# Contracting 128 partitions, the last 32 of them zeros, in the qkv, fc1, query and projection products

## The chip, the cores and the metric

The kernel runs on one Trainium2 chip, on all 8 of its NeuronCores, which lie on two dies of four. Each core has the engines TensorE (PE in the views), VectorE (DVE), ScalarE (ACT), GpSimd (POOL) and SyncE (SP), which issues the transfers. The 32 images are split over the cores, four to each, and the cores exchange nothing. The metric is the device time of the slowest core, in microseconds (us). Before the change it is 389.17 us, the median of 3 runs from 387.04 to 390.96.

## What is computed

Each image has 96 channels and 56 x 56 places. First x gets a group norm, a position term, a circular convolution along the height with one filter of 56 taps per channel, and a residual. Then comes a block of attention without a softmax, beside a small MLP:

```python
x = x + _L0_conv_ref(_gn(x), L0_conv_weight, L0_conv_bias, L0_conv_meta_pe)
# second half, on xs = tokens of _gn(x), C = 96, HIDDEN = 384, 8 heads of 12
xn = (xs - mu) / jnp.sqrt(var + EPS) * ln_g + ln_b
mid = jax.nn.silu(xn @ fc1_w + fc1_b) @ fc2_w + fc2_b
q, k, v = split(xs @ qkv_w)            # per head
q = q / jnp.linalg.norm(q, axis=-1, keepdims=True)
k = k / jnp.linalg.norm(k, axis=-1, keepdims=True)
attn = jnp.einsum('bhld,bhle->bhde', k, v)
o = 0.5 * v + 1.0 / math.pi * jnp.einsum('bhld,bhde->bhle', q, attn)
o = o / jnp.linalg.norm(o, axis=-1, keepdims=True)
x = x + (o + mid) @ proj_w + proj_b
```

## The kernel before

The kernel is written engine by engine, with semaphores between the engines; the order on each engine is the order of its code, and nothing is scheduled by a tool. Channels lie on partitions, so most tiles are 96 partitions high.

**Opening** (the first 85 us or so). The images are loaded, their group norm is taken, they are turned so that the height lies on partitions (`conv_fwd`, L612), convolved channel by channel (`conv`, L633), and turned back (`conv_back`, L645). The list `OPENING` sets the order, the same for every engine. Between these steps TensorE runs *idle* products, `keep_clock` at L560: 128 partitions of zeros by 512 columns in bf16, whose results nobody reads.

The group norm of image 0 is a short chain over the engines: DVE's statistics, two products with `group_avg`, DVE's `gn_ve` (L936), the reciprocal root on POOL (`gn_rstd`, L1371, which is the first thing that POOL does in this program), and DVE's shift (L942). Scaling, turning and convolving image 0 all wait for it.

**Tiles.** Then 28 tiles of 448 places (7 an image, four chunks of 112 tokens each) go through a pipeline of `NT` slots. In slot s TensorE works on several tiles at once, by fixed lags: tile s to tokens (L665) and back to channels (L674), qkv and fc1 of tile s-1, fc2 and the sum k*v (`attend`, L699) of tile s-2, the query product (L726) nine slots late, and the projection (`proj`, L772) one later. At each image's last tile `fold_queries` (L708) folds the sum k*v with the query weights into `w_qa`; it is here, at an image's boundary, that TensorE's order has DVE and ACT in between. The query products of the last image are all done at the end, one behind the other, in the tail.

qkv, fc1 and fc2 are split products: each operand is written as an upper and a lower part in float32r, and three products (L679, L680, L681) add up in PSUM. Query, projection and attend are plain float32 products, which the trace shows as two passes each. Per tile that makes 12 products of qkv (4 chunks x 3), 9 of fc1 (3 x 3) and 9 of fc2, 8 passes of query and 2 of proj.

**Which products contract how much.** The contraction of qkv, fc1, query and proj is over the 96 channels: their operands `w_qkv_hi/lo`, `w_1_hi/lo`, `w_qa`, `w_p`, `xn`, `xn_hi/lo` and `oT` are 96 partitions high. fc2 contracts the hidden units in three lots of 128 partitions, so it fills all 128. attend, the turn to channels and the turn of the output contract the 112 tokens of a chunk.

In the views' lines the operand form reads *partitions contracted \* columns of the stationary operand*, then the moving operand's shape: `96*128 96x448` contracts 96 partitions. Two names are shortened there: `w_hi`, `w_lo` are `w_1_hi`, `w_1_lo`, and `first` and `shared` are the tiles that hold `kv`, `v_q`, `o_sb` and `o_hat`.

Of the kernel before, what the change touches and what calls it, by code (L numbers as in the profile page):

```python
# [30 lines left out]
F32 = mybir.dt.float32  # L31
# [13 lines left out]
HIDDEN = 4 * C  # L45
# [192 lines left out]
def build(nc, x, circ_d, pe_d, consts, qkv_w, proj_w, vecs_d, fc1_w, fc1_b, fc2_w, out):  # L238
# [3 lines left out]
    with ExitStack() as ctx:  # L242
        def sb(name, shape, dt=F32):
            return ctx.enter_context(nc.sbuf_tensor(name, shape, dt))
# [4 lines left out]
        def sem(name):  # L249
            return ctx.enter_context(nc.semaphore(name))  # L250
# [10 lines left out]
        v_q, o_sb, o_hat = shared[0:TOK, 0:VQ_RING], shared[0:TOK, VQ_RING:VQ_RING + O_RING], shared[0:TOK, VQ_RING + O_RING:]  # L261
        pe_c = sb("pe_c", [C, S])
        pe_s = sb("pe_s", [C, B, S])
        w_qkv_hi, w_qkv_lo = sb("w_qkv_hi", [C, 3 * C], F32R), sb("w_qkv_lo", [C, 3 * C], F32R)
        w_1_hi, w_1_lo = sb("w_1_hi", [C, HIDDEN], F32R), sb("w_1_lo", [C, HIDDEN], F32R)
        w_qT = sb("w_qT", [C, C])
        w_2p_hi, w_2p_lo = sb("w_2p_hi", [128, HM, C], F32R), sb("w_2p_lo", [128, HM, C], F32R)
        w_p = sb("w_p", [C, C])
        vecs = sb("vecs", [C, 5])
        b_1 = sb("b_1", [128, HM])  # L270
        b_2 = sb("b_2", [C, 1])
# [14 lines left out]
        w_1 = xs[:, 0, 0:HIDDEN]  # L286
        w_qkv = xs[:, 1, 0:3 * C]
        xn_t = sb("xn_t", [TOK, CH * C])
        xn = sb("xn", [C, XN_RING, TILE])
        xn_hi, xn_lo = sb("xn_hi", [C, SPLIT_RING, TILE], F32R), sb("xn_lo", [C, SPLIT_RING, TILE], F32R)  # L290
        k_hat = sb("k_hat", [TOK, CH * C])
        a_acc = sb("a_acc", [C, C])
        a_bd = sb("a_bd", [C, C])
        w_qa = sb("w_qa", [C, 2, C])
        hid = sb("hid", [128, HM, TILE])
        hid_hi, hid_lo = sb("hid_hi", [128, HM, TILE], F32R), sb("hid_lo", [128, HM, TILE], F32R)
        o_sq = sb("o_sq", [TOK, SQ_RING, CH * C])
        oT = sb("oT", [C, OT_RING, TILE])


        ln_st = sb("ln_st", [TOK, CH, 6])
# [35 lines left out]

        s_ident, s_vecs, s_const, s_circ = sem("s_ident"), sem("s_vecs"), sem("s_const"), [sem("s_circ0"), sem("s_circ1")]
        s_setup_pe, s_setup_dve, s_setup_act, s_setup_pool = [sem(f"s_setup_{e}") for e in ("pe", "dve", "act", "pool")]
        s_memset = sem("s_memset")  # L340
        s_load0 = [sem(f"s_load0_{p}") for p in range(len(PIECES))]
        s_load = [None] + [sem(f"s_load{i}") for i in range(1, B)]
        s_store = sem("s_store")
# [56 lines left out]
        def image(n):  # L400
            return n // TPI
# [64 lines left out]
        def query_bank(n):  # L466
            if n >= TAIL:
                return TAIL_QUERY_BANKS[n - TAIL]
            return p_out if qa_slot(n) < NT else p_conv
# [6 lines left out]
        def proj_bank(n):  # L476
            if n >= TAIL:
                return TAIL_PROJ_BANKS[(n - TAIL) % len(TAIL_PROJ_BANKS)]
            return p_out if qa_slot(n) < NT - 1 else p_qkv1

        def by_scalar(n):

            return n in FINISHED_BY_SCALAR
# [36 lines left out]
        @block.sync  # L520
        def _(sp):
            weights = [(hid[0:C, 1, 0:HIDDEN], fc1_w),
                       (hid[:, 0, 0:HM * C].rearrange("p (m c) -> p m c", m=HM), fc2_w.rearrange("(m p) c -> p m c", p=128)),
                       (w_qkv, qkv_w), (w_p[:], proj_w), (b_1[:], fc1_b)]
            for p, (first, end) in enumerate(PIECES):
                part = slice(TILE * first, TILE * end)
                sp.dma_start(x1[:, 0, part], x_d[0, :, part]).then_inc(s_load0[p], 16)
                if p == 1:
                    sp.dma_start(const[:], consts).then_inc(s_ident, 16)
            for dst, src in [(vecs[:], vecs_d), (pe_c[:], pe_d)]:  # L530
                sp.dma_start(dst, src).then_inc(s_vecs, 16)
            for dst, src in weights:
                sp.dma_start(dst, src).then_inc(s_const, 16)
            sp.dma_start(x1[:, 1, :], x_d[1]).then_inc(s_load[1], 16)
            sp.dma_start(x1[:, 2, :], x_d[2]).then_inc(s_load[2], 16)
            for r, col in enumerate(COLUMNS):
                sp.dma_start(circ[col:col + S], circ_d).then_inc(s_circ[r], 16)
            for i in range(3, B):
                sp.dma_start(x1[:, i, :], x_d[i]).then_inc(s_load[i], 16)

            stores = 0
            for n in range(NT):

                if n % TPI == TPI - 1 and image(n) < B - 1:
                    sp.wait_ge(s_fin, n + 1)
                    sp.dma_start(out_d[image(n)], x1[:, image(n), :]).then_inc(s_store, 16)
                    stores += 1
                elif image(n) == B - 1:
                    sp.wait_ge(*finished(n))
                    sp.dma_start(out_d[B - 1, :, cols(n)], x1[:, B - 1, cols(n)]).then_inc(s_store, 16)  # L550
                    stores += 1
            sp.wait_ge(s_store, 16 * stores)
# [3 lines left out]
        def _(pe):  # L556
# [97 lines left out]
            def to_tokens(n):  # L654
                if due(n):
                    if n == 0:
                        for done_by, steps in SETUP_DONE:
                            pe.wait_ge(done_by, steps)
                    pe.wait_ge(s_xs, n + 1)
                    wait(pe, s_norm, n)  # L660
                    wait(pe, s_acc, done(n - LAG_A))
                    if due(n - LAG_FOLD - 1) and (n - LAG_FOLD - 1) % TPI == TPI - 1:
                        pe.wait_ge(s_wqa, image(n - LAG_FOLD - 1) + 1)
                    for k in range(CH):
                        mm = pe.transpose(p_tok[0:TOK, C * k:C * k + C], xs[:, n % 2, TOK * k:TOK * k + TOK], ident[0:C, 0:C])  # L665
                    mm.then_inc(s_tok, 1)
# [10 lines left out]
            def split_product(dst, l_hi, l_lo, r_hi, r_lo, first=True, last=True):  # L677

                pe.matmul(dst, l_hi, r_lo, start=first, stop=False)  # L679
                pe.matmul(dst, l_hi, r_hi, start=False, stop=False)  # L680
                return pe.matmul(dst, l_lo, r_hi, start=False, stop=last)  # L681

            def qkv(n, k):
                if due(n):
                    if k == 0:
                        pe.wait_ge(s_xn_lo, n + 1)
                    wait(pe, s_kv, CH * n + k - 1)
                    t, r = slice(TOK * k, TOK * k + TOK), n % SPLIT_RING
                    split_product(p_qkv[k % 2][0:TOK, 0:3 * C], xn_hi[:, r, t], xn_lo[:, r, t],
                                  w_qkv_hi[:], w_qkv_lo[:]).then_inc(s_qkv, 1)  # L690

            def attend(n):

# [16 lines left out]
            def query(n):  # L710
                if due(n):
                    pe.wait_ge(s_wqa, image(n) + 1)
                    if qa_slot(n) < NT:
                        wait(pe, s_mid, done(qa_slot(n) - LAG_FC2 + 1))
                        wait(pe, s_fin, queried_before(qa_slot(n) - 1))
                    elif n < TAIL:
                        wait(pe, s_o, n)
                    else:
                        if query_bank(n) is p_out:
                            pe.wait_ge(s_mid, NT)  # L720
                        for before in reversed(range(TAIL - 1, n)):
                            if query_bank(before) is query_bank(n):
                                pe.wait_ge(s_o, before + 1)
                                break
                    for k in range(CH):
                        mm = pe.matmul(query_bank(n)[0:TOK, C * k:C * k + C], xn[:, n % XN_RING, TOK * k:TOK * k + TOK],  # L726
                                       w_qa[:, image(n) % 2, :], start=True, stop=True)
                    mm.then_inc(s_qa, 1)

            def fc1(n, m):  # L730
                if due(n):
                    wait(pe, s_silu, HM * n + m)
                    h, r = slice(128 * m, 128 * m + 128), n % SPLIT_RING
                    split_product(p_hid[:, 0:TILE], w_1_hi[:, h], w_1_lo[:, h],
                                  xn_hi[:, r], xn_lo[:, r]).then_inc(s_fc1, 1)

            def out_to_channels(n):
                if n < NT - 1:
# [22 lines left out]
            def proj(n):  # L761
                pe.wait_ge(s_oT_sb, n + 1)
                if qa_slot(n) < NT - 1:
                    wait(pe, s_o, queried_before(qa_slot(n) + 2))
                    wait(pe, s_mid, done(qa_slot(n) + 1 - LAG_FC2 + 1))
                    wait(pe, s_fin, n)
                elif n < TAIL:
                    pe.wait_ge(s_kv, CH * NT)
                    wait(pe, s_fin, n)
                elif not by_scalar(n):  # L770
                    proj_bank_free(n)
                pe.matmul(proj_bank(n)[0:C, 0:TILE], w_p[:], oT[:, n % OT_RING], start=not by_scalar(n), stop=True).then_inc(s_proj, 1)  # L772

            def proj_bank_free(n):

# [588 lines left out]

        @block.gpsimd
        def _(pool):
            pool.wait_ge(s_memset, 1)

            def gn_rstd(norm, i):
# [162 lines left out]
```

## Time and profile before

| | |
|---|---|
| median of 3 runs | 389.17 us (387.04 to 390.96) |
| profiled execution | 389.39 us |
| its span (slowest core) | 387.6 us |
| spans of the 8 cores | 378.2 to 387.6 us |
| PE busy | 352.8 us (91%), 2881 products |
| DVE busy | 307.1 us (79%) |
| ACT busy | 266.4 us (69%) |
| POOL busy | 247.9 us (64%) |

The span runs from a core's first to its last instruction; the time of the execution holds a little more around it. The granted clock is the share of its full speed at which TensorE runs: 1.0 is 2.4 GHz, 0.5 is 1.2 GHz, and a number between the two is a mean over a stretch that has both. A busy TensorE is not one at its peak: products are pipelined, so what a product costs is read from its start to the next one's start, and not from its duration. PEld is the loading of the stationary operand, which runs beside the products.

### The profile page before, as it was taken

What the parts mean: (1) busy time and instruction counts of PE and PEld (TensorE: products, weight loads), DVE (VectorE), ACT (ScalarE), POOL (GpSimd) and SP (SyncE); (2) the same over time, 40 slices, a digit from 0 to 9 for tenths busy, and PEclk for the clock granted to TensorE, in tenths of its full rate; (3) what the DMA queues carried; (4) which work ended last, traced back from release to release, by engine and by line L of the source; (5) the groups of instructions that cost most, each with busy time, mean ns of one, the idle gap of its engine ahead of it and who ended that gap; (6) DMA issues with size and microseconds to landing.
All of it is one profiled execution on the core that took longest, in us unless ns stands there. A gap on an engine that the chain in (4) does not pass through costs nothing.

```text
span 387.6 us, 8665 instructions; the slowest of 8 cores (378.2 to 387.6 us)
## 1 busy us (share of the span) xinstructions
PE 352.8 (91%) x2881; PEld 290.1 (75%) x2881; DVE 307.1 (79%) x949; ACT 266.4 (69%) x607; POOL 247.9 (64%) x330
## 2 busy tenths in 40 slices
PE   6686989998998898979999998999999999998985
PEld 2454768876887687868878887888788888886752
DVE  6378477645798899976899999998988888887595
ACT  1368377435888777856878886888788888884152
POOL 0144131003588889875889886888899989988041
PEclk9668999999999999977999999999999999998599
DMA  7998100000000000000000000300000030000016
GB/s 196 228 183 181 31 2 4 2 3 2 0 3 1 1 3 2 0 0 3 0 3 0 3 0 2 125 2 3 1 3 0 3 125 2 2 2 1 2 36 212
DMA packets 3335, 13.26 MB, mean 34 GB/s; under 512 B 1228, under 2 KB 2316, under 8 KB 2604
## 3 DMA queue, kind: packets, MB, share of 16 engines
q1 hardware_dynamic: 3292, 12.72, 13.5%
q8 instruction: 23, 0.38, 0.4%
q14 instruction: 20, 0.16, 0.2%
HBM read 7.91 MB, written 4.82 MB: 33 GB/s over the span
## 4 chain that ended last, share of the span: by engine, by line
PE 55%; DVE 13%; issue 10%; DMA 9%; POOL 6%; ACT 3%; SPq 2%; POOLq 0%; DVEq 0%; ACTq 0%
DMA x<-in_x 9%; PE p_out L772 4%; PE p_out L726 4%; PE p_tok L699 4%; PE p_hid L679 3%; PE p_out L679 3%; PE p_hid L680 3%; PE p_hid L681 3%; PE p_out L680 3%; PE p_out L681 3%; PE p_qkv L679 3%; PE p_qkv L680 3%; PE p_qkv L681 3%; PE p_tok L665 2%; PE p_ch L674 2%
## 5 line engine op out<-in xcount | busy, mean ns | idle before, releaser
L454 POOL TENSOR_TENSOR hid_lo<-hid,hid_hi 128x448 fp32r<-128x448 f32 x55 | 62.2, 1148 | 1.1 <-ACT hid_hi L1275 1.1
L1261 ACT ACTIVATE first<-p_qkv 112x192 f32<-112x192 f32 x112 | 36.7, 328 | 32.2 <-PE p_qkv L681 30.2
L1268 ACT ACTIVATE hid<-p_hid,b 128x448 f32<-128x448 f32 x84 | 53.6, 638 | 7.5 <-PE p_hid L681 4.7
L1275 ACT CAST hid_hi<-hid 128x448 fp32r<-128x448 f32 x84 | 48.2, 575 | 7.4 <-PE p_out L681 6.5
L1402 POOL TENSOR_TENSOR ln_r<-ln_ve,pool_k 112x4 f32<-112x4 f32 x28 | 28.2, 1007 | 27.2 <-DVE ln_ve L990 26.7
L1411 POOL TENSOR_TENSOR xn_lo<-xn,xn_hi 96x448 fp32r<-96x448 f32 x28 | 31.8, 1137 | 11.8 <-ACT xn_hi L1245 11.7
L1006 DVE TENSOR_REDUCE ss<-first 112x32 f32<-112x384 f32 x56 | 30.6, 546 | 9.4 <-ACT first L1262 9.3
L679 PE MATMUL p_qkv<-w_qkv_lo,xn_hi 96*112 96x288 f32 x112 | 35.9, 320 | 0.0
L679 PE MATMUL p_out<-hid_lo,w_2p_hi 128*96 128x448 f32 x84 | 32.7, 389 | 3.3 <-issue 3.3
L1262 ACT COPY first<-p_qkv 112x192 f32<-112x192 f32 x112 | 35.5, 317 | 0.0
L460 POOL TENSOR_TENSOR shared<-shared,y 112x384 f32<-112x384 f32 x27 | 23.4, 873 | 18.3 <-DVE y L1047 18.3
L679 PE MATMUL p_hid<-xn_lo,w_hi 96*128 96x448 f32 x84 | 34.1, 406 | 0.0
L680 PE MATMUL p_qkv<-w_qkv_hi,xn_hi 96*112 96x288 f32 x112 | 33.4, 298 | 0.0
L681 PE MATMUL p_qkv<-w_qkv_hi,xn_lo 96*112 96x288 f32 x112 | 33.4, 298 | 0.0
L680 PE MATMUL p_out<-hid_hi,w_2p_hi 128*96 128x448 f32 x84 | 31.5, 375 | 0.0
L681 PE MATMUL p_out<-hid_hi,w_2p_lo 128*96 128x448 f32 x84 | 31.3, 373 | 0.0
L680 PE MATMUL p_hid<-xn_hi,w_hi 96*128 96x448 f32 x84 | 31.2, 372 | 0.0
L681 PE MATMUL p_hid<-xn_hi,w_lo 96*128 96x448 f32 x84 | 31.2, 371 | 0.0
L560 PE MATMUL p_ch<-idle 128*128 128x512 bf16 x89 | 29.2, 436 | 1.7 <-DVE idle L877 1.2
L699 PE MATMUL p_tok<-first,k_hat 112*96 112x96 f32 x224 | 24.6, 254 | 1.9 <-POOL k_hat L1445 1.8
L1445 POOL TENSOR_TENSOR k_hat<-first,s_k 112x384 f32<-112x384 f32 x28 | 25.6, 914 | 0.2
L699 PEld LDWEIGHTS p_tok<-first,k_hat 112*96 112x96 f32 x224 | 22.4, 168 | 3.9 <-POOL k_hat L1445 3.3
(204 smaller groups left out, 1015.1 us busy)
## 6 DMA issues: line engine op xcount, KB each, us to landing
x<-in_x SPq DMA_DIRECT2D x3, 1176.0 KB, 19.1
out<-x SPq DMA_DIRECT2D x3, 1176.0 KB, 6.3
shared<-in_circ SPq DMA_DIRECT2D x2, 1176.0 KB
out<-x SPq DMA_DIRECT2D x7, 168.0 KB, 2.6
x<-in_x SPq DMA_DIRECT2D x3, 336.0 KB, 4.5
hid<-in_fc_w SPq DMA_DIRECT2D x2, 144.0 KB, 5.6
const<-in_consts SPq DMA_DIRECT2D x1, 208.0 KB, 5.5
x<-in_x SPq DMA_DIRECT2D x1, 168.0 KB, 6.6
```

What stands on the lines that cost most here:

```text
L454: ops.tensor_tensor(hid_lo[:, m], hid[:, m], hid_hi[:, m].bitcast(F32), ALU.subtract).then_inc(s_hid_lo[m], 1)
L560: pe.matmul(dst[:], idle[:, 0:128], idle[:], start=True, stop=True)
L679: pe.matmul(dst, l_hi, r_lo, start=first, stop=False)
L680: pe.matmul(dst, l_hi, r_hi, start=False, stop=False)
L681: return pe.matmul(dst, l_lo, r_hi, start=False, stop=last)
L699: mm = pe.matmul(p_a, k_hat[:, C * k:C * k + C], kv[:, n % 2, k, C:2 * C], start=(k == 0), stop=(k == CH - 1))
L1006: dve.tensor_reduce(ss[:, n % 2, KH * (half + 1):KH * (half + 2)], sqr[:, 2 * half:2 * half + 2, :].rearrange("p k (h d) -> p (k h) d", d= ...
L1261: nc.scalar.activation(sqr[:, k, :], src[0:TOK, 0:2 * C], ACT.Square, scale=ROOT_SCALE)
L1262: nc.scalar.copy(kv[:, n % 2, k, :], src[0:TOK, C:3 * C]).then_inc(s_kv, 1)
L1268: nc.scalar.activation(hid[:, m], p_hid[:, 0:TILE], ACT.Silu, bias=b_1[:, m:m + 1]).then_inc(s_silu, 1)
L1275: nc.scalar.copy(hid_hi[:, m], hid[:, m]).then_inc(s_hid_hi, 1)
L1411: nc.gpsimd.tensor_tensor(xn_lo[:, r], xn[:, n % XN_RING], xn_hi[:, r].bitcast(F32), ALU.subtract).then_inc(s_xn_lo, 1)
```

## The change

Ten tiles are allocated 128 partitions high in place of 96. The names that the rest of the program uses are the first 96 partitions of them (`sb_padded`), so loads, copies and subtractions write what they wrote. POOL sets the partitions 96 to 127 of each to zero before anything else it does. The products named above read all 128 partitions of both operands, so that they add 32 products of zero by zero to each sum. TensorE waits once, at the first tile, for the ten memsets (`s_pad`).

```diff
+        padded = {}
+
+        def sb_padded(name, shape, dt=F32):
+
+            padded[name] = sb(name, [128, *shape], dt)
+            return padded[name][0:C]
...
-        w_qkv_hi, w_qkv_lo = sb("w_qkv_hi", [C, 3 * C], F32R), sb("w_qkv_lo", [C, 3 * C], F32R)
-        w_1_hi, w_1_lo = sb("w_1_hi", [C, HIDDEN], F32R), sb("w_1_lo", [C, HIDDEN], F32R)
+        w_qkv_hi, w_qkv_lo = sb_padded("w_qkv_hi", [3 * C], F32R), sb_padded("w_qkv_lo", [3 * C], F32R)
+        w_1_hi, w_1_lo = sb_padded("w_1_hi", [HIDDEN], F32R), sb_padded("w_1_lo", [HIDDEN], F32R)
...
-        w_p = sb("w_p", [C, C])
+        w_p = sb_padded("w_p", [C])
...
-        xn = sb("xn", [C, XN_RING, TILE])
-        xn_hi, xn_lo = sb("xn_hi", [C, SPLIT_RING, TILE], F32R), sb("xn_lo", [C, SPLIT_RING, TILE], F32R)
+        xn = sb_padded("xn", [XN_RING, TILE])
+        xn_hi, xn_lo = sb_padded("xn_hi", [SPLIT_RING, TILE], F32R), sb_padded("xn_lo", [SPLIT_RING, TILE], F32R)
...
-        w_qa = sb("w_qa", [C, 2, C])
+        w_qa = sb_padded("w_qa", [2, C])
...
-        oT = sb("oT", [C, OT_RING, TILE])
+        oT = sb_padded("oT", [OT_RING, TILE])
...
-                        for done_by, steps in SETUP_DONE:
+                        for done_by, steps in [*SETUP_DONE, (s_pad, len(padded))]:
                             pe.wait_ge(done_by, steps)
...
-                    split_product(p_qkv[k % 2][0:TOK, 0:3 * C], xn_hi[:, r, t], xn_lo[:, r, t],
-                                  w_qkv_hi[:], w_qkv_lo[:]).then_inc(s_qkv, 1)
+                    split_product(p_qkv[k % 2][0:TOK, 0:3 * C], padded["xn_hi"][:, r, t], padded["xn_lo"][:, r, t],
+                                  padded["w_qkv_hi"][:], padded["w_qkv_lo"][:]).then_inc(s_qkv, 1)
...
-                        mm = pe.matmul(query_bank(n)[0:TOK, C * k:C * k + C], xn[:, n % XN_RING, TOK * k:TOK * k + TOK],
-                                       w_qa[:, image(n) % 2, :], start=True, stop=True)
+                        mm = pe.matmul(query_bank(n)[0:TOK, C * k:C * k + C], padded["xn"][:, n % XN_RING, TOK * k:TOK * k + TOK],
+                                       padded["w_qa"][:, image(n) % 2, :], start=True, stop=True)
...
-                    split_product(p_hid[:, 0:TILE], w_1_hi[:, h], w_1_lo[:, h],
-                                  xn_hi[:, r], xn_lo[:, r]).then_inc(s_fc1, 1)
+                    split_product(p_hid[:, 0:TILE], padded["w_1_hi"][:, h], padded["w_1_lo"][:, h],
+                                  padded["xn_hi"][:, r], padded["xn_lo"][:, r]).then_inc(s_fc1, 1)
...
-                pe.matmul(proj_bank(n)[0:C, 0:TILE], w_p[:], oT[:, n % OT_RING], start=not by_scalar(n), stop=True).then_inc(s_proj, 1)
+                pe.matmul(proj_bank(n)[0:C, 0:TILE], padded["w_p"][:], padded["oT"][:, n % OT_RING], start=not by_scalar(n), stop=True).then_inc(s_proj, 1)
...
         def _(pool):
+            for tile in padded.values():
+                pool.memset(tile[C:].bitcast(F32), 0.0).then_inc(s_pad, 1)
             pool.wait_ge(s_memset, 1)
```

On POOL the only thing that moves is what stands in front of the first instruction of the kernel proper, `gn_rstd` of image 0. Before, at the start of POOL's program:

```order
5 L1365 UNCONDITIONAL_BRANCH
6 L1371 ISA
7 L1371 TENSOR_TENSOR gn_a_in<-gn_ve_in,pool_k 96x1
```

The same place in the changed kernel, whose lines stand some lines lower:

```order
5 L1372 UNCONDITIONAL_BRANCH
6 L1375 MEMSET w_qkv_hi 32x288
7 L1375 MEMSET w_qkv_lo 32x288
8 L1375 MEMSET w_hi 32x384
9 L1375 MEMSET w_lo 32x384
10 L1375 MEMSET w_p 32x96
11 L1375 MEMSET xn 32x4480
12 L1375 MEMSET xn_hi 32x896
13 L1375 MEMSET xn_lo 32x896
14 L1375 MEMSET w_qa 32x192
15 L1375 MEMSET oT 32x1344
16 L1380 ISA
17 L1380 TENSOR_TENSOR gn_a_in<-gn_ve_in,pool_k 96x1
```

Ten memsets have come ahead of `gn_rstd`. On TensorE, DVE, ACT and SP every row stands where it stood: TensorE has 1178 rows before and after, and a product's row names its moving columns and its output, which are the same. In the middle of a slot, for one, it reads after the change (fc1's last product, a qkv of three, an fc2 of three):

```order
560 L688 MATMUL p_hid<-xn_hi,w_lo 128x448
561 L686 MATMUL p_qkv<-w_qkv_lo,xn_hi 112x288
562 L687 MATMUL p_qkv<-w_qkv_hi,xn_hi 112x288
563 L688 MATMUL p_qkv<-w_qkv_hi,xn_lo 112x288
564 L686 MATMUL p_out<-hid_lo,w_2p_hi 96x448
565 L687 MATMUL p_out<-hid_hi,w_2p_hi 96x448
566 L688 MATMUL p_out<-hid_hi,w_2p_lo 96x448
```

Only the lines differ from before, L679 to L681 there; what changed is the number of partitions that the first four read, which these rows don't show.

## Rows read from the trace of the kernel before

**Rows 1.** Page: TensorE's granted clock in 40 slices, and the waits' chain by engine.

```profile
PEclk9668999999999999977999999999999999998599
...
PE 55%; DVE 13%; issue 10%; DMA 9%; POOL 6%; ACT 3%; SPq 2%; POOLq 0%; DVEq 0%; ACTq 0%
```

**Rows 2.** View of the cores: span of each, mean granted clock.

```profile
core 0: 378.2 us, clock 0.975
core 1: 387.6 us, clock 0.951
...
core 4: 385.4 us, clock 0.946
core 5: 384.9 us, clock 0.949
```

**Rows 3.** Timeline, core 1, TensorE (start us, us, engine, line, operation, operands, count).

```profile
256.91 0.37 PE L681 MATMUL p_out<-hid_hi,w_2p_lo 128*96 128x448 f32 x1
...
257.12 0.36 PE L679 MATMUL p_hid<-xn_lo,w_hi 96*128 96x448 f32 x1
...
257.32 0.36 PE L680 MATMUL p_hid<-xn_hi,w_hi 96*128 96x448 f32 x1
```

**Rows 4.** Core 1: stretch, length, busy (count) PE PEld DVE ACT POOL, PEclk, DMA.

```profile
173.70:178.90 5.20, 5.20 (x19) 4.56 (x20) 3.04 (x18) 2.28 (x6) 1.80 (x3) 0.50 0.02 5
...
356.40:363.20 6.80, 6.80 (x37) 6.80 (x38) 4.31 (x10) 1.05 (x2) 1.90 (x4) 0.50 0.00 0
```

**Rows 5.** Stretches of core 0, same columns.

```profile
226.20:229.60 3.40, 1.92 (x14) 1.60 (x12) 3.37 (x6) 1.85 (x6) 1.75 (x2) 1.00 0.00 0
229.70:233.00 3.30, 3.30 (x10) 2.75 (x11) 3.02 (x17) 0.60 (x2) 1.77 (x3) 0.50 0.02 5
233.10:236.00 2.90, 2.56 (x19) 2.27 (x18) 1.76 (x3) 2.76 (x9) 2.41 (x5) 1.00 0.00 0
```

**Rows 6.** Stretches of core 7, in the opening.

```profile
6.80:10.00 3.20, 1.60 (x8) 0.52 (x6) 1.49 (x4) 0.00 (x0) 0.00 (x0) 1.00 0.98 240
10.20:13.40 3.20, 1.15 (x7) 0.63 (x7) 1.00 (x5) 0.00 (x0) 0.56 (x1) 1.00 1.09 257
```

**Rows 7.** Stretches of cores 0, 1, 1, 4, 4, 5, in that order.

```profile
130.00:200.00 70.00, 63.03 (x436) 55.04 (x435) 63.62 (x212) 54.66 (x137) 59.76 (x82) 1.00 0.01 1
...
130.00:200.00 70.00, 63.53 (x404) 55.44 (x403) 60.85 (x208) 51.80 (x129) 55.40 (x77) 0.93 0.01 1
...
345.00:375.00 30.00, 27.35 (x155) 21.66 (x153) 22.43 (x61) 11.89 (x29) 13.08 (x18) 0.83 0.00 1
...
130.00:200.00 70.00, 63.51 (x418) 55.51 (x416) 61.73 (x207) 53.58 (x134) 57.54 (x81) 0.95 0.01 1
...
345.00:375.00 30.00, 26.96 (x148) 20.56 (x146) 22.78 (x61) 11.48 (x26) 12.90 (x19) 0.83 0.00 1
...
130.00:200.00 70.00, 63.59 (x394) 55.39 (x393) 58.88 (x202) 50.66 (x125) 53.24 (x74) 0.90 0.00 1
```

**Rows 8.** Timeline, core 1, TensorE: query products at full and at low clock.

```profile
350.64 0.95 PE L726 MATMUL p_conv<-w_qa,xn 96*112 96x96 f32 x8
351.43 0.55 PE L749 MATMUL p_ch<-const,shared 112*96 112x112 f32 x4
...
357.89 1.70 PE L726 MATMUL p_conv<-w_qa,xn 96*112 96x96 f32 x8
359.38 1.70 PE L726 MATMUL p_tok<-w_qa,xn 96*112 96x96 f32 x8
```

**Rows 9.** Timeline, core 1, POOL: its first wait.

```profile
12.16 0.56 POOL L1371 TENSOR_TENSOR gn_a_in<-gn_ve_in,pool_k 96x1 f32<-96x1 f32 x1 [11.71 <-DVE gn_ve_in L936]
```

**Rows 10.** Timeline, core 1, DVE: a memset and the shift.

```profile
1.61 0.48 DVE L881 MEMSET p_conv<- 32x512 f32 x1 [0.17 <-issue]
...
13.86 0.21 DVE L942 SCALAR_TENSOR_TENSOR gn_b_in<-gn_far_in,gn_mv_in,gn_a_in 96x1 f32<-96x1 f32 x1
```

**Rows 11.** Groups by form, POOL: a subtraction (count, busy us, mean ns).

```profile
L1380 POOL TENSOR_TENSOR w_lo<-xs,w_hi 96x384 fp32r<-96x384 f32 x1 | 1.0, 997 | 4.0 <-ACT w_hi L1210 4.0
```

More of the change, by code:

```diff
@@ L339, in build @@
         s_setup_pe, s_setup_dve, s_setup_act, s_setup_pool = [sem(f"s_setup_{e}") for e in ("pe", "dve", "act", "pool")]
-        s_memset = sem("s_memset")
+        s_memset, s_pad = sem("s_memset"), sem("s_pad")
         s_load0 = [sem(f"s_load0_{p}") for p in range(len(PIECES))]
```

## The prediction

> **What bounds the kernel now.** The chain of waits is read first: 55% of it is TensorE's, and the clock row of the page stands at full speed except in the opening, around the middle and near the end [rows 1]. The reader is to see there that TensorE sets the time for most of the run, and that its clock is not even. So next comes the view of the cores: their work is the same, and their spans are not. Core 0 has 378.2 us at a mean granted clock of 0.975, core 1, which sets the time, 387.6 us at 0.951 [rows 2]. The clock has two levels, 1.0 (2.4 GHz) and 0.5 (1.2 GHz), so a mean m over a span s holds 2 x (1 - m) x s of low clock: 18.9 us on core 0, 38.0 us on core 1. The 9.4 us between the two spans stand beside 19.1 us of low clock. The question for this change is thus double: what it does to a product, and what it does to the clock.
>
> **A product of 128 partitions costs what one of 96 costs.** The change makes no product longer in its moving direction; it only fills the last quarter of the contraction. The trace has both kinds one after the other, with 448 moving columns at full clock: from the last product of fc2 (128 partitions) to the next start are 0.21 us, from the first of fc1 (96 partitions) to the next 0.20 us, and they last 0.37 and 0.36 us [rows 3]. The view rounds to 0.01 us, so this is no difference that it can tell. The passes that change, 31 a tile (12 of qkv, 9 of fc1, 8 of query, 2 of proj) on 28 tiles, are therefore costed at nothing. The bound above it: were each of the 868 dearer by the whole 0.01 us, that would be 8.7 us. Below nothing there is no reason for one, since the moving columns, which the product has to stream, are the same. I take zero, as a rounding is the likelier cause.
>
> **What the clock does with the partitions of a product.** This is the term that decides. Three comparisons of stretches, all by the view that sums engines over stretches.
> First, what is needed to come back from the low level. On core 1 the tail's query products (96 partitions) keep TensorE busy for 6.80 of 6.80 us, and the clock is 0.50 all the way [rows 4]. On core 0, after another fall, TensorE is as fully busy for 3.30 of 3.30 us with, mostly, fc2's products of 128 partitions, and the clock is back at 1.00 right behind them [rows 5]. In the middle of core 1 it was fully busy from 173.7 to 178.9 us, the first part of it with qkv and fc1 of 96 partitions, and was low throughout [rows 4].
> Second, what is needed to stay high. On core 0 TensorE is busy 1.92 of 3.40 us with products of 96 partitions (to tokens, qkv, fc1) and then stands; the clock falls [rows 5]. On core 7 it is busy 1.60 of 3.20 us, a smaller share, with the idle products of 128 partitions, and stays at 1.00 [rows 6].
> Third, the same image boundary lowers the clock on one core and not on another: from 130 to 200 us core 0 has 1.00, core 5 has 0.90, core 4 has 0.95 [rows 7]. It is a near thing there, and little is needed to tip it.
> All of this reads as if a product counted toward the clock by the partitions it fills, zeros or not. If so, fc1, qkv, query and proj count a third more (128/96) after the change: some falls at the boundaries do not happen, and after those that do, the 96-partition work that now leaves the clock low brings it back as fc2 did on core 0.
> [...]
>
> **The price of low clock.** At full clock the eight passes of a query take 0.79 us from start to start of what follows, at low clock 1.49 us from query to query [rows 8]. A microsecond of low clock in dense TensorE work thus loses (1.49 - 0.79) / 1.49 = 0.47 us. The spans agree: 9.4 / 19.1 = 0.49.
>
> **The sum, core by core.** The low stretches behind the opening: core 1 has 2 x 0.07 x 70 = 9.8 us between 130 and 200 us and 2 x 0.17 x 30 = 10.2 us between 345 and 375. Core 4 has 2 x 0.05 x 70 = 7 us between 130 and 200 and 2 x 0.17 x 30 = 10.2 us between 345 and 375; core 5 has 2 x 0.10 x 70 = 14 us in the middle [rows 7]. The shortest low stretch in the rows is core 0's, 3.4 us from 229.7 to 233.1 [rows 5]; I take that for what is left of a fall, and at the middle boundary either that or nothing.
> Core 1: 0.47 x (9.8 - 3.4 to 9.8) = 3.0 to 4.6 us in the middle, 0.47 x (10.2 - 3.4) = 3.2 us in the tail, so 387.6 becomes 379.8 to 381.4. Core 4: 1.7 to 3.3 and 3.2 us off 385.4, so 378.9 to 380.5. Core 5: 0.47 x (14 - 3.4) = 5.0 us off 384.9, so 379.9. Core 0 gains at most 1.6 us. The slowest core then stands at about 380.8. The profiled execution took 389.39 us beside its span of 387.6, 1.8 us more, and lies 0.2 us above the median of 389.17. The sum: 380.8 + 1.8 = 382.6; I say 382.5. The low clock of the opening stays, since none of the changed products runs there.
>
> **The ten memsets on POOL.** They are new: 32 partitions by 288, 288, 384, 384, 96, 4480, 896, 896, 192 and 1344 elements, 9248 in all, in front of everything POOL does. Behind them is queued gn_rstd of image 0, which DVE's shift and then the whole opening wait for. POOL stands idle for 11.71 us before it, from 0.45 us on; it starts at 12.16 and takes 0.56 [rows 9], and the shift that reads it runs at 13.86 [rows 10]. So it may start 1.1 us later at no cost, and the memsets have about 12.8 us of cover, 1.39 ns an element. No memset of size on POOL is in the trace. Lower bound: DVE's memset of 32x512 takes 0.48 us, 0.94 ns an element [rows 10], so 8.7 us, hidden. Upper bound: POOL's subtraction on 96x384, two inputs read, takes 997 ns, 2.6 ns an element [rows 11], so 24.0 us, and gn_rstd starts at 24.5 instead of 13.3, 11.2 us late. A memset reads nothing, so it is nearer to the first: I take hidden. What then reaches TensorE is one more semaphore at its first tile, long passed.
> The skill has a price ("GPSIMD Engine Reference", 3.1, Elementwise): 769 ns for 512 elements in the best case of a loop, 1.5 ns each. By that the memsets would end at 14.3 us and the sum be about a microsecond higher.
>
> **The rivals.**
> The clock goes by busy time alone: TensorE's row of work is what it was, the memsets are hidden, and the time stays at 389.2. [...] For it: some falls come with less TensorE work than others, and one could put the late rise of the tail to the query's weight loads. Against it: the three comparisons of [rows 4 to 6]. Chance 0.20.
> The clock does count partitions, but the gain is half lost: the stretches after a stall end no sooner than on core 4 today (7 us), or DVE, which the chain also names with 13% [rows 1], takes over where TensorE gets faster. Then core 1 keeps two stretches of 7 us: 387.6 - 0.47 x (20 - 14) = 384.8, with 1.8 that is 386.6. Against it: core 0 shows 378.2 us with the same DVE work. Chance 0.12.
> The other side: POOL's memsets at the price of its own two-input rows. Place: gn_rstd of image 0. Price 11.2 us, so 393.8 with the clock's gain, and 400.6 without. It starts to cost at 1.39 ns an element and eats the whole gain of 6.7 us at (12.8 + 6.7) / 9248 = 2.1 ns. Chance 0.07.
> The forecast, clock by partitions and memsets hidden or nearly so: 0.61.
>
> **How the numbers follow.** The predicted time is that of the likeliest case, 382.5 us. Its own range is 379.5 (a lucky set of boundaries, no fall on the slow cores) to 385.5 (memsets at 1.7 ns, 2.9 us late). The range over the cases takes in the unchanged clock: 379.5 to 389.5; what it leaves out is the memset case and a little at each end. Over 1% faster is below 385.3 us; 1% is about what a measurement of this kernel can tell from no change. The forecast and a small part of the second rival lie there: 0.64. Within 1%: 0.29. Over 1% slower, above 393.1: 0.07.
>
> **What would show it.** Right: the clock row of the page without its dips in the middle and near the end, or with dips of 3.4 us; spans of the eight cores closer to each other, near 380; fc1, qkv and query with the same mean as before. Right on POOL: ten memset rows that end before 13 us and gn_rstd of image 0 at 12 to 13 us. Wrong: the tail's query products at 1.49 us again in a core where the clock fell; a start-to-start of fc1 above 0.21 us; gn_rstd at 15 us or later, and conv after it.

## The result, and the profile after

The changed kernel takes 384.82 us against 388.37 us, the medians of 20 runs each; the ratio is 0.9894 with a 95% interval of 0.9872 to 0.9916. It is about 1.1% faster, where the forecast had 382.5 us. The medians are of all executions; the ratios and their intervals leave out the slow ones, those more than 1.5% above the fastest of their kernel or with one die slowed, which are 5 of the 20 here, two of them at 405 us.

The execution that was profiled with the change came out long (389.48 us), through a single core, 2, to which this section comes back. The rows below are of its other cores or of a second profile of the same kernel, `e12_change_again`, whose time is 384.07 us in the median (0.9918, 0.9890 to 0.9946, of before on its chip).

The page of that second profile, the same two lines as [rows 1]:

```profile
PEclk9576899999999999999999999999999999999799
...
PE 61%; DVE 12%; issue 10%; POOL 9%; ACT 5%; DMA 2%; POOLq 0%; SPq 0%; DVEq 0%; ACTq 0%
```

The dip in the middle is gone; the one near the end is smaller. The chain is TensorE's even more than before. The view of its cores, as in [rows 2]:

```profile
core 0: 380.1 us, clock 0.964
core 1: 378.9 us, clock 0.977
core 2: 382.2 us, clock 0.960
core 3: 376.7 us, clock 0.973
core 4: 378.4 us, clock 0.977
core 5: 378.3 us, clock 0.968
core 6: 377.8 us, clock 0.973
core 7: 376.4 us, clock 0.973
```

The slowest core had 387.6 us and now has 382.2; the fastest had 378.2 and now has 376.4. (On the chip of the second profile the kernel before takes 387.12 us, 2.3 us less than in its own profile, so these spans differ by more than the change is worth.) The difference sits where it was forecast. Stretches of core 2, the slowest (length, busy and count of PE, PEld, DVE, ACT, POOL, then PEclk and DMA), which answer to [rows 7]:

```profile
130.00:200.00 70.00, 62.95 (x434) 55.09 (x433) 63.82 (x218) 55.08 (x137) 58.97 (x82) 1.00 0.01 2
200.00:340.00 140.00, 136.92 (x938) 117.58 (x936) 122.46 (x426) 116.14 (x287) 124.59 (x167) 1.00 0.06 19
340.00:372.00 32.00, 28.89 (x172) 22.47 (x170) 26.14 (x71) 14.43 (x34) 16.05 (x22) 0.89 0.02 7
```

From 130 to 200 us the clock holds 1.00, where the slow cores had 0.90 to 0.95. In the tail 2 x 0.11 x 32 = 7 us of low clock are left.

Counted over all cores, the gain is mostly in the middle. In the profile before, seven of eight cores have 0.90 to 0.95 from 130 to 200 us; in the two profiles of the change one of sixteen has. In the tail, from 340 to 380 us, two of eight cores had 0.87; now four of sixteen have 0.91, so falls there are about as frequent as before and shorter.

The one core whose middle still falls is core 2 of the first profile, the one that made its execution long, with a span of 387.7 us:

```profile
130.00:200.00 70.00, 63.27 (x412) 54.94 (x410) 61.73 (x209) 52.43 (x132) 57.33 (x77) 0.95 0.01 1
```

With 7 us of low clock there and 7 us in its tail it looks as the prediction's second rival had it. Three of the 20 executions lie between 386.7 and 389.6 us.

How the low clock in the tail ends is in the timeline of TensorE on core 2 of the second profile, which answers to [rows 8]:

```profile
348.65 0.37 PE L688 MATMUL p_hid<-xn_hi,w_lo 128*128 128x448 f32 x1
350.03 0.92 PE L706 MATMUL p_tok<-first,k_hat 112*96 112x96 f32 x8 [1.01 <-POOL k_hat L1454]
...
352.04 0.41 PE L715 MATMUL p_tok<-a_bd,w_qT 96*96 96x96 f32 x2 [0.49 <-DVE a_bd L1070]
352.78 1.81 PE L733 MATMUL p_qkv<-w_qa,xn 128*112 128x96 f32 x8 [0.33 <-ACT w_qa L1298]
...
357.36 1.70 PE L733 MATMUL p_qkv<-w_qa,xn 128*112 128x96 f32 x8
358.86 1.10 PE L733 MATMUL p_conv<-w_qa,xn 128*112 128x96 f32 x8
359.80 0.92 PE L779 MATMUL p_qkv<-oT,w_p 128*96 128x448 f32 x2
```

TensorE stands 1.01, 0.49 and 0.33 us, the clock falls, the queries run at low clock (357.36 to 358.86 is 1.50 us for eight passes), and then the clock comes back inside the last of them (0.94 us to the next start). With 96 partitions it did not come back until after the queries [rows 4]; in the profile before, core 1 was still low behind them, in the projection and the first products of fc2:

```profile
363.30:366.60 3.30, 3.30 (x11) 2.08 (x10) 1.55 (x5) 0.00 (x0) 0.00 (x0) 0.50 0.00 0
```

The products themselves cost the same. The timeline of core 7 in the first profile, fc2 and then fc1, now both 128 partitions, as [rows 3]:

```profile
345.66 0.36 PE L688 MATMUL p_out<-hid_hi,w_2p_lo 128*96 128x448 f32 x1
345.86 0.37 PE L686 MATMUL p_hid<-xn_lo,w_hi 128*128 128x448 f32 x1
346.07 0.37 PE L687 MATMUL p_hid<-xn_hi,w_hi 128*128 128x448 f32 x1
346.27 0.36 PE L688 MATMUL p_hid<-xn_hi,w_lo 128*128 128x448 f32 x1
```

Starts are 0.20 and 0.21 us apart. A longer stretch says the same: from 240 to 340 us, at full clock, core 0 has 674 products on record before and 678 in the second profile after. And POOL, at the start of core 7, which answers to [rows 9]:

```profile
2.12 3.83 POOL L1375 MEMSET xn<- 32x4480 f32 x1
...
7.66 1.22 POOL L1375 MEMSET oT<- 32x1344 f32 x1
13.66 0.56 POOL L1380 TENSOR_TENSOR gn_a_in<-gn_ve_in,pool_k 96x1 f32<-96x1 f32 x1 [4.78 <-DVE gn_ve_in L943]
```

The memset of `xn` costs 3.83 us for 4480 elements, 0.855 ns each. All ten are done at 8.88 us, and POOL then waits 4.78 us more for DVE. They are hidden. (On the eight cores this instruction starts between 11.70 and 13.63 us before and between 11.75 and 14.20 us in this profile, each time behind DVE.)

### The profile page after: what moved, and what is told of

It is laid out like the page before. It is cut to its first block, busy times and chain, and to the rows that moved or that the text cites. A ratio compares the mean times of both kernels' runs of the same rounds, so it can differ in the third digit from the quotient of the medians.

```text
span 387.7 us, 8675 instructions; the slowest of 8 cores (375.7 to 387.7 us)
## 1 busy us (share of the span) xinstructions
PE 352.9 (91%) x2881; PEld 289.2 (75%) x2881; DVE 306.8 (79%) x949; ACT 266.7 (69%) x607; POOL 256.8 (66%) x340
## 4 chain that ended last, share of the span: by engine, by line
PE 57%; DVE 11%; issue 9%; DMA 9%; POOL 8%; ACT 3%; SPq 2%; POOLq 0%; DVEq 0%; ACTq 0%
DMA shared<-in_circ 9%; PE p_out L779 4%; PE p_out L733 4%; PE p_tok L706 4%; PE p_hid L686 3%; PE p_out L686 3%; PE p_hid L687 3%; PE p_hid L688 3%; PE p_out L687 3%; PE p_out L688 3%; PE p_qkv L686 3%; PE p_qkv L687 3%; PE p_qkv L688 3%; PE p_ch L567 2%; PE p_root L640 2%
## 5 line engine op out<-in xcount | busy, mean ns | idle before, releaser
L686 PE MATMUL p_qkv<-w_qkv_lo,xn_hi 128*112 128x288 f32 x112 | 35.7, 319 | 0.0
L686 PE MATMUL p_out<-hid_lo,w_2p_hi 128*96 128x448 f32 x84 | 31.6, 377 | 3.3 <-issue 3.3
L686 PE MATMUL p_hid<-xn_lo,w_hi 128*128 128x448 f32 x84 | 34.1, 406 | 0.0
L688 PE MATMUL p_qkv<-w_qkv_hi,xn_lo 128*112 128x288 f32 x112 | 33.4, 298 | 0.0
L687 PE MATMUL p_qkv<-w_qkv_hi,xn_hi 128*112 128x288 f32 x112 | 33.4, 298 | 0.0
L567 PE MATMUL p_ch<-idle 128*128 128x512 bf16 x89 | 31.2, 464 | 1.2 <-DVE idle L884 1.2
L687 PE MATMUL p_hid<-xn_hi,w_hi 128*128 128x448 f32 x84 | 31.4, 373 | 0.0
L688 PE MATMUL p_hid<-xn_hi,w_lo 128*128 128x448 f32 x84 | 31.1, 370 | 0.0
```

Of the source, the lines that this page charges most:

```text
L567: pe.matmul(dst[:], idle[:, 0:128], idle[:], start=True, stop=True)
```

## The experiments

Two theories stood against each other at first. P: the granted clock goes by the partitions that a product fills, so the change acts through the clock. T: the clock goes by busy time alone. Others came up on the way and are named with their runs. All ratios are against the kernel before, run on the same chip.

### The padded tiles without the padded products

```diff
-    split_product(..., padded["xn_hi"][:, r, t], padded["xn_lo"][:, r, t], padded["w_qkv_hi"][:], padded["w_qkv_lo"][:])
+    split_product(..., xn_hi[:, r, t], xn_lo[:, r, t], w_qkv_hi[:], w_qkv_lo[:])
...
```

(the same for fc1, query and proj)

> The padded tiles and their ten memsets stay, but every product reads 96 partitions again. Theory P (the granted clock goes by the partitions that a product fills): the gain is gone, 388.4 us like before, and in the profile most cores show the low clock again between 130 and 200 us. Rival L (the gain comes from the changed layout or from what the memsets do to the opening, and not from the products): 384.8 us, as with the whole change, and the middle stays at 1.00 on most cores.

Measured: 388.46 us, ratio 1.0011 (0.9989 to 1.0033). The gain is gone. Its slowest core, 6, has the middle and the tail of before back:

```profile
130.00:200.00 70.00, 63.56 (x415) 55.43 (x413) 61.83 (x213) 53.13 (x133) 56.75 (x78) 0.95 0.01 2
...
340.00:372.00 32.00, 29.59 (x181) 24.29 (x178) 23.36 (x63) 13.91 (x35) 16.88 (x24) 0.84 0.00 1
```

In this profile all eight cores are low in the middle (0.90 to 0.95) and four in the tail (0.87). Layout and memsets do nothing that this interval could tell; L falls. The gain is in what the products read: the instructions, their columns and their order are those of the change, and only the 32 zero partitions are gone. That is also what speaks most plainly against T.

### One half of the products each

> Only the query and the projection products contract 128 partitions; qkv and fc1 contract 96. Theory P: the tail, which is all query and projection, gets shorter low stretches, the middle boundary is helped a little since fc1 and qkv fill most of the time around it: between 386 and 388 us, low clock in the middle on about five of eight cores. Rival T (busy time alone): 388.4 us.

Measured: 385.79 us, 0.9948 (0.9922 to 0.9974), just under the range that P gave. Four cores are below 1.00 in the middle, three at 0.95 and one at 0.98, and three in the tail. From 340 to 372 us one of these has 0.89, like the fallen tails of the change, and two have 0.95, that is 3.2 us of low clock, here core 1:

```profile
340.00:372.00 32.00, 28.76 (x179) 21.79 (x178) 27.12 (x74) 15.48 (x36) 16.96 (x23) 0.95 0.07 19
```

So queries that fill 128 partitions can bring the clock back in about 3 us, but not every time.

> Only qkv and fc1 contract 128 partitions; query and projection contract 96. Theory P: the boundary in the middle keeps its clock on most cores, the tail does not: where a tail falls it stays low for 10 us. About 385.5 to 387 us, more of the gain than with query and projection alone. Rival T: 388.4 us.

Measured: 389.63 us, 1.0037 (1.0016 to 1.0058): a little slower than before. This is a miss of theory P's number, and the more telling one. The spans of its cores:

```profile
core 0: 385.9 us, clock 0.947
core 1: 375.6 us, clock 0.977
core 2: 377.5 us, clock 0.973
core 3: 385.9 us, clock 0.946
core 4: 387.7 us, clock 0.938
```

Some cores are as fast as any of the change, some are as slow as before. Two of the eight are low in the middle (0.95), and four in the tail, where the kernel before had two. Core 4 by stretches:

```profile
346.00:349.60 3.60, 2.15 (x14) 1.29 (x13) 2.32 (x6) 2.15 (x4) 3.52 (x5) 1.00 0.00 0
349.70:376.90 27.20, 26.26 (x93) 18.78 (x94) 16.20 (x41) 5.81 (x13) 6.91 (x10) 0.50 0.03 11
```

Its middle is clean (1.00 from 130 to 200 us), and all is lost in the tail: 27.2 us of low clock on end, with TensorE busy for 26.26 of them. The Trainium skill puts the clock down to how busy the engine has been ("TensorE: Matmul & The Clock Gate", Part 1, What's actually happening). These 26.26 busy microseconds at 1.2 GHz, most of them in products that contract 96 or 112 partitions, do not agree with that read as busy time. Why fc2's six products at 359 us did not end this stretch, as they seem to have done on other cores, stays open, and so does why more tails fall here than in the kernel before, in which fewer products fill 128 partitions.

### Fewer partitions in fc2

```diff
-                    split_product(p_out[0:C, 0:TILE], w_2p_hi[:, m, :], w_2p_lo[:, m, :], hid_hi[:, m], hid_lo[:, m],
+                    split_product(p_out[0:C, 0:TILE], w_2p_hi[0:C, m, :], w_2p_lo[0:C, m, :], hid_hi[0:C, m], hid_lo[0:C, m],
```

> The kernel before, with fc2 contracting only the first 96 of each 128 hidden units, which leaves a quarter of them out of the sum; instructions, columns and waits are the same. Theory P: the opposite of the change. Falls come in more stretches and low stretches last longer, since fc2 is what brought the clock back: 391 to 396 us. Rival T: busy time is the same, so 388.4 us and the same low stretches as before.

Measured: 397.28 us in the median of 7 runs; six of the seven are between 395.6 and 398.4, one is at 385.7, below the kernel before. With that spread there is no ratio and no interval. The six are 8 to 10 us above the kernel before (388.07), most of them past the top of the range of P. In them it is single cores, on the one die or the other, that are long. The view of the cores:

```profile
core 0: 395.5 us, clock 0.918
...
core 3: 382.1 us, clock 0.960
core 4: 395.5 us, clock 0.918
...
core 7: 381.9 us, clock 0.968
```

Core 0 has 0.90 from 130 to 200 us and 0.77 from 340 to 372:

```profile
130.00:200.00 70.00, 63.58 (x395) 55.39 (x394) 58.83 (x200) 50.72 (x127) 53.91 (x75) 0.90 0.01 1
...
340.00:372.00 32.00, 29.58 (x170) 24.57 (x169) 22.07 (x58) 15.02 (x38) 17.28 (x24) 0.77 0.00 1
```

The middle is no worse than before: six of eight cores are at 0.90 to 0.95, where seven were. Nearly all of the loss is in the tail, where six of eight cores have 0.70 to 0.79 from 340 to 380 us. Core 0's low stretch there is as long as core 4's of the run before, and as busy:

```profile
357.90:385.10 27.20, 26.26 (x93) 18.71 (x93) 16.21 (x40) 6.01 (x13) 6.92 (x10) 0.50 0.05 14
```

In that run fc2 filled 128 partitions, so a stretch of 27 us does not need the narrower fc2. What differs is how many cores have a long one: six of eight here, one of eight there. No instruction was added or lengthened; the kernel does less arithmetic and is slower in six executions of seven. This agrees with P and speaks against T, more weakly than the run with the padded tiles unread.

### Ones in place of zeros

```diff
-            for tile in padded.values():
-                pool.memset(tile[C:].bitcast(F32), 0.0).then_inc(s_pad, 1)
+            for name, tile in padded.items():
+                pool.memset(tile[C:].bitcast(F32), 1.0 if name in ("xn", "w_1_hi", "w_1_lo", "oT") else 0.0).then_inc(s_pad, 1)
```

> The changed kernel, but one operand of fc1, query and projection has 1.0 in its last 32 partitions (w_1, xn, oT), the other keeps zeros, so each sum is what it was. Theory P counts partitions, not values: 384.8 us, no different from the change. Rival V (the zeros are what helps, a lighter load on the chip's power): back toward 388 us.

Measured: 384.39 us, 0.9912 (0.9881 to 0.9943), not to be told from the change. One operand's padding may be ones; what is in it makes no difference that shows here. V falls in this form; random values in both operands were not tried.

### Idle products where TensorE stands

What was left after the change was the fall at the start of the tail. The next runs fill the waits there instead of strengthening the work behind them.

```diff
-                    pe.wait_ge(s_khat, n + 1)
+                    if n < NT - 1:
+                        pe.wait_ge(s_khat, n + 1)
...
+                    if n == NT - 1:
+                        keep_clock(p_tok, 4)
+                        pe.wait_ge(s_khat, n + 1)
                     for k in range(CH):
                         mm = pe.matmul(p_a, k_hat...
...
+                    if n == NT - 1:
+                        keep_clock(p_qkv0, 2)
                     pe.wait_ge(s_abd, image(n) + 1)
...
+                    if n == TAIL:
+                        keep_clock(p_qkv0, 1)
                     pe.wait_ge(s_wqa, image(n) + 1)
```

> The changed kernel, with seven idle products of 128 partitions and 512 columns put where TensorE stands at the start of the tail: four ahead of the last attend, two ahead of the last fold, one ahead of the first tail query. They compute nothing that is read. Theory P with the tail as what is left on the slowest core: tails no longer fall, the slowest core loses 6.8 us of low clock in many executions: 382 to 383.5 us. Rival M (what is left on the slowest core is the middle and the opening): 384.5 us, no gain over the change.

Measured: 382.45 us, 0.9849 (0.9820 to 0.9879). TensorE at the start of the tail, core 0:

```profile
348.10 0.81 PE L567 MATMUL p_tok<-idle 128*128 128x512 bf16 x3
349.04 0.92 PE L710 MATMUL p_tok<-first,k_hat 112*96 112x96 f32 x8
...
353.44 0.95 PE L741 MATMUL p_tok<-w_qa,xn 128*112 128x96 f32 x8
354.23 0.95 PE L741 MATMUL p_qkv<-w_qa,xn 128*112 128x96 f32 x8
```

The idle products lie inside the wait for `k_hat` (1 us before), and the queries follow each other by 0.79 us. No core has a low tail. M falls: the tail was what held the slowest core in most executions.

The second run adds idle products in the middle:

```diff
-                    pe.wait_ge(s_norm, n + 1)
                     wait(pe, s_xn_hi, n)
                     wait(pe, s_oT_sb, queried_before(n - 1))
+                    if n == LAG_QA:
+                        keep_clock(p_ch, 6)
+                    pe.wait_ge(s_norm, n + 1)
```

> As the run with idle products in the tail, and six more ahead of the turn to channels of slot 9, where TensorE stands 1.4 us for DVE in the middle. Theory P: no core falls at the middle boundary or in the tail; what spreads the cores is then the opening alone: 380.5 to 382.5 us. Rival M2 (idle products lengthen the waits that they fill): slower than with the tail alone.

Measured: 382.33 us, 0.9837 (0.9810 to 0.9863), inside P's range, but not to be told from the run with the tail alone. After the padding, the middle boundary falls seldom. In the two profiles of the change and the one with ones it falls on 2 of 24 cores, but those two, of 387.7 and 387.6 us, make their executions 389 us long.

> The kernel before, unpadded, with the same thirteen idle products. Theory P: it holds the clock where they stand, but a fall elsewhere still takes 10 us to mend, so it gets part of the gain, 384 to 386.5 us. If padding adds nothing once the stalls are filled, it is as fast as the padded one with them, 381 to 382.5 us. Rival T2 (the idle products don't reach the clock): 388.4 us.

Measured: 383.63 us, 0.9880 (0.9851 to 0.9909), a little under P's range and above that of the other reading. So thirteen idle products in the unpadded kernel do as much as the padding (0.9894 and 0.9918), as far as the intervals tell. Padding and idle products together give 0.9837; that interval overlaps with the one here by a little, so what padding adds to them is not sure. Core 7, the slowest there:

```profile
130.00:200.00 70.00, 64.24 (x439) 55.45 (x438) 63.67 (x212) 55.43 (x137) 59.62 (x83) 1.00 0.01 2
...
340.00:372.00 32.00, 30.27 (x200) 22.12 (x200) 27.90 (x76) 16.48 (x39) 17.90 (x23) 1.00 0.08 25
```

No core of that profile is low in the middle or in the tail. Both ways meet in the same place: the granted clock at the boundary and in the tail. The idle products are bf16 and 512 columns wide, so these runs do not say which of their properties holds the clock.

### The loss of the half with qkv and fc1

> Only qkv and fc1 contract 128 partitions (that alone gave 389.6 us), with the seven idle products at the start of the tail. Theory P, with the loss of that kernel sitting in tails that fall and that its 96-partition queries can't bring back: the idle products prevent the fall, and the time drops to 382 to 383.5 us. Rival S (padding qkv and fc1 slows the products or the steady part): it stays within 1.5 us of 389.6.

Measured: 381.85 us (4 runs), 0.9855 (0.9824 to 0.9887). That is a little under P's range. Seven idle products take the ratio from 1.0037 to 0.9855 (the two kernels ran on different chips). S falls: padding qkv and fc1 costs nothing that shows, and that kernel's loss sat in the fallen tail.

### The memsets twice

```diff
-                        for done_by, steps in [*SETUP_DONE, (s_pad, len(padded))]:
+                        for done_by, steps in [*SETUP_DONE, (s_pad, 2 * len(padded))]:
...
-            for tile in padded.values():
-                pool.memset(tile[C:].bitcast(F32), 0.0).then_inc(s_pad, 1)
+            for again in range(2):
+                wait(pool, s_pad, again * len(padded))
+                for tile in padded.values():
+                    pool.memset(tile[C:].bitcast(F32), 0.0).then_inc(s_pad, 1)
```

> The changed kernel with its ten memsets done twice on POOL, some 8.2 us more in front of gn_rstd of image 0. They end at about 17.2 us instead of 8.9; the cover reached to 13.3 us, so gn_rstd and with it the opening come 4 us late: conv begins 4 us later, and the time is 388 to 389 us. Rival H (the opening waits for the loads anyway): 384.8 us.

Measured: 385.76 us, 0.9966 (0.9942 to 0.9990), 1.7 us above the change on the same chip (384.07). POOL, core 6:

```profile
16.08 1.22 POOL L1377 MEMSET oT<- 32x1344 f32 x1
17.39 0.56 POOL L1382 TENSOR_TENSOR gn_a_in<-gn_ve_in,pool_k 96x1 f32<-96x1 f32 x1
```

gn_rstd starts at 17.39 us, 4.1 us past the cover that I had given it, and the time rises by 1.7 us only, where I had expected 388 to 389 us, and H no rise. Neither was right: the cover does end, and more than half of the lateness is then made up. On core 0 conv begins at 41.27 us instead of 38.41, on core 1 at 42.09 instead of 40.13; where in the opening the rest is made up was not followed.

### The best version, and the change beside it

> The changed kernel itself, beside the others on this chip: 384 to 385.5 us, 0.989 to 0.992 of before.

> The padded kernel with the thirteen idle products, once more beside the change: 381.5 to 383 us, 0.993 to 0.996 of the change. What spreads the cores is the low clock of the opening.

Measured: the change 384.07 us, 0.9918 (0.9890 to 0.9946); padding with all thirteen idle products 381.44 us, 0.9842 (0.9815 to 0.9869), the fastest kernel of this study. Two of its cores, 4 (375.3 us) and then 5 (379.8 us):

```profile
0.00:45.00 45.00, 36.76 (x296) 23.51 (x297) 29.71 (x65) 23.27 (x32) 20.42 (x26) 0.81 0.76 177
45.00:375.00 330.00, 310.19 (x2607) 259.47 (x2602) 276.19 (x885) 243.08 (x575) 236.17 (x314) 1.00 0.05 16
...
0.00:45.00 45.00, 33.08 (x210) 21.17 (x212) 26.93 (x57) 22.25 (x30) 19.41 (x25) 0.77 0.82 176
45.00:375.00 330.00, 313.21 (x2688) 262.82 (x2686) 278.45 (x891) 243.95 (x577) 236.57 (x315) 1.00 0.05 14
```

Behind the opening both have the full clock up to 375 us. In the first 45 us core 5 has issued 210 products and core 4 has issued 296; what still spreads the cores lies in the opening. Its low clock is only a part of that: 2 x 0.04 x 45 = 3.6 us more of it on core 5, 1.7 us of time at 0.47, out of the 4.5 us between the two spans. The rest was not followed.

## Why the prediction came out as it did

**Products cost the same:** right. Starts stay 0.20 to 0.21 us apart, as many products fit into 100 us of full clock as before, and the loss of the half with qkv and fc1, which could have spoken against it, went away with seven idle products.

**The clock counts partitions:** that they matter is right: reading 96 again takes the gain away (1.0011) with the same instructions, and filling less in fc2 made six of seven executions 8 to 10 us longer. The rival of a clock that goes by busy time alone had 0.20 and is out. But a plain count of filled partitions is not the whole of it. Queries that fill 128 bring the clock back after 3.2 us on two cores of the run with query and projection, but on core 7 of the changed kernel it is low for 6.7 us, TensorE being busy for 6.38 of them; and the half with qkv and fc1 fills more than the kernel before and lost. The prediction's second comparison was also weaker than it read: core 7's products there were idle ones in bf16, core 0's were float32, so more than the partitions differed. The prediction had named queries at 1.49 us, in a core where the clock fell, as a sign of being wrong. That sign came up (1.50 us): the padding was to bring the clock back during the queries as fast as fc2 did, and it does so at times only.

**The price of low clock, 0.47 us a microsecond:** about right. Cores 1 and 7 of the first profile have the same stretches up to 340 us. Then core 1 has 1.00 and core 7 has 0.89 over 32 us, 7 us of low clock:

```profile
340.00:372.00 32.00, 28.73 (x189) 21.16 (x188) 28.47 (x79) 16.30 (x38) 17.36 (x24) 1.00 0.10 31
...
340.00:372.00 32.00, 28.93 (x174) 22.48 (x172) 26.13 (x71) 14.54 (x34) 16.05 (x22) 0.89 0.02 6
```

Their spans are 379.4 and 382.3 us: 2.9 / 7 = 0.41.

**What is left of a fall:** this is the step that failed, a term of the sum that was mis-sized. The prediction took core 0's 3.4 us, "the shortest low stretch in the rows", for what is left of a fall. That core had run fc2 right behind it; in the tail the queries come first, and in all four fallen tails of the two profiles of the change what is left is 7 us. That the queries load weights nearly as long as they compute may be why; no run tests it. With 7 instead of 3.4 in the tail, core 1's sum gives 381.5 to 383.1 us in place of 379.8 to 381.4, and with the 1.8 us around the span 383.3 to 384.9. The measured 384.8 is at its upper end, where some low clock is left in the middle; with the clean middle that most cores now have it would be 383.3, so about 1.5 us of the miss are not explained by this term. The second rival had said just that (low stretches of 7 us) and gave it 0.12; it overshot, 386.6, since it left 7 us in the middle as well, where most cores now have none.

**The slowest of eight:** the sum went core by core from the profile before, and took for granted that the cores without a fall in the tail would stay without one. In the second profile cores 0 and 2 fall there, in the first cores 2 and 7, and in both the time is that of one of them. The slowest core's opening counts too: core 2 of the second profile has 0.73 over the first 45 us, where core 1 before had 0.81. So the number came within 2.3 us of the measured one partly by luck: the baseline was also 0.8 us lower than the median of 3 runs had it, which hides as much of the miss.

**The memsets:** right. (Their cover of 12.8 us over 9248 elements is 1.38 ns each, not 1.39.) The largest takes 0.855 ns an element against the bound of 0.94 that I leaned on. The Trainium skill's 769 ns for 512 elements, 1.5 ns each ("GPSIMD Engine Reference", 3.1, Elementwise), is its best case for an unrolled loop and was the wrong figure to take; for the smallest bodies the same section gives 1.03 cycles an element, at its 1.2 GHz an estimate of 0.86 ns, and this trace agrees with that one. What lateness past the cover would cost was overstated: 4.1 us late cost 1.7, where the prediction took it one for one.

## What to carry to other kernels

When cores that do the same work differ in time, read the granted clock by stretches before anything else: here the gain lies in what follows a few waits of 0.3 to 1.4 us in front of dense TensorE work. A contraction of 96 could be padded to 128 at no cost that showed in the products, and the clock held better; but filling the wait itself with idle products of full height did as much with thirteen instructions. Both together were the fastest, 0.9842 and 0.9837, by a margin that the intervals hardly separate from the idle products alone (0.9880). Judge such a change on all of its parts: half of this padding was no faster than none, by the interval 0.2 to 0.6% slower.

## What the hardware did that I had not expected

A kernel can stay at 1.2 GHz for 27.2 us with TensorE busy 26.26 of them. Contracting 96 of 128 hidden units, less work in as many instructions, took 395.6 to 398.4 us in six executions of seven, in place of 388.1. A memset on POOL, 32 partitions by 4480 elements, took 3.83 us, 0.855 ns an element; the shorter ones took more an element, 0.42 us for 384.
